# Graph attention followed by multi-head attention: second score terms folded on DVE from the evacuated features, with a fourth feature buffer, more dummy products, later constants and new orders

**Profiler page.** One profiled execution on the slowest core, in us unless ns is written; L12 is line 12 of the kernel. 1 busy time (PEld: TensorE's weight loads), 2 busy tenths in 40 slices (PEclk: granted clock), 3 DMA queues, 4 the chain that ended last, 5 costly groups with the idle time before them and its releaser, 6 DMA issues.

```text
span 173.2 us, 4857 instructions; the slowest of 8 cores (167.7 to 173.2 us)
## 1 busy us (share of the span) xinstructions
PE 154.5 (89%) x1222; PEld 134.6 (78%) x1222; DVE 139.4 (81%) x419; ACT 116.0 (67%) x386; POOL 78.1 (45%) x93
## 2 busy tenths in 40 slices
PE   5956999988599999998989989999999999999760
PEld 2314899977499999988979979798997988897540
DVE  1349848999989985796766899999988999789873
ACT  3224328689569879757757452557999999999900
POOL 0007003743995782672556785842122560044612
PEclk9995589999879999999999999999999999999995
DMA  3899998100000000000000000000000000001112
GB/s 48 220 292 236 269 182 262 47 0 0 6 0 0 2 4 0 2 4 0 4 4 0 0 0 6 0 0 6 2 0 4 2 6 0 4 0 37 61 61 93
DMA packets 5106, 8.05 MB, mean 46 GB/s; under 512 B 468, under 2 KB 3796, under 8 KB 4952
## 3 DMA queue, kind: packets, MB, share of 16 engines
q1 hardware_dynamic: 4736, 7.60, 16.6%
q10 hardware_dynamic: 344, 0.14, 0.4%
HBM read 6.70 MB, written 1.05 MB: 45 GB/s over the span
## 4 chain that ended last, share of the span: by engine, by line
PE 55%; DVE 14%; issue 10%; ACT 9%; DMA 5%; POOL 2%; SPq 1%; DVEq 1%; POOLq 0%; ACTq 0%
DMA e_all<-w_heads 5%; ACT e_all L830 5%; PE psum L529 4%; PE psum L582 4%; PE psum L499 3%; DVE p3t_all L957 3%; PE psum L574 3%; PE psum L500 3%; PE psum L540 3%; PE psum L501 3%; PE psum L541 3%; PE psum L542 3%; PE psum L644 2%; PE psum L561 2%; PE psum L617 2%
## 5 line engine op out<-in xcount | busy, mean ns | idle before, releaser
L1193 POOL TENSOR_TENSOR em_lo<-em_all,em_hi 128x512 fp32r<-128x512 f32 x16 | 21.6, 1353 | 14.7 <-ACT em_hi L745 14.7
L1238 POOL TENSOR_TENSOR rstd<-ve,neg_half 128x1 f32<-128x1 f32 x24 | 14.1, 588 | 28.5 <-DVE ve L1055 28.2
L830 ACT ACTIVATE e_all<-e_all,nb 128x128 f32<-128x128 f32 x64 | 24.9, 405 | 0.0
L540 PE MATMUL psum<-wout_hi,em_lo 128*128 128x258 f32 x64 | 19.2, 300 | 0.9 <-POOL em_lo L1193 0.9
L717 ACT ACTIVATE wh<-psum,one 128x344 f32<-128x344 f32 x24 | 12.7, 543 | 10.5 <-PE psum L501 9.3
L499 PE MATMUL psum<-w_hi,xt_lo 128*128 128x344 f32 x44 | 17.1, 389 | 1.1 <-DVE em_all L1012 0.7
L542 PE MATMUL psum<-wout_hi,em_hi 128*128 128x258 f32 x64 | 18.1, 283 | 0.0
L541 PE MATMUL psum<-wout_lo,em_hi 128*128 128x258 f32 x64 | 18.1, 282 | 0.0
L1175 POOL TENSOR_TENSOR xt_lo<-xt,xt_hi 128x256 fp32r<-128x256 f32 x6 | 5.4, 902 | 25.8 <-ACT xt_hi L710 25.8
L529 PE MATMUL psum<-p1t,wh 128*128 128x128 f32 x128 | 16.4, 277 | 0.4 <-ACT p1t L732 0.2
L529 PEld LDWEIGHTS psum<-p1t,wh 128*128 128x128 f32 x128 | 15.5, 193 | 1.3 <-issue 1.0
(11 more groups left out here) (149 smaller groups left out, 482.4 us busy)
## 6 DMA issues: line engine op xcount, KB each, us to landing
x_all<-w_out SPq DMA_DIRECT2D x1, 1024.0 KB, 13.0
xn<-x SPq DMA_DIRECT2D x1, 1024.0 KB, 18.2
out<-fin SPq DMA_DIRECT2D x8, 128.0 KB, 1.8
ffn_w<-w_ffn SPq DMA_DIRECT2D x1, 768.0 KB, 16.1
tail<-w_attn SPq DMA_DIRECT2D x3, 256.0 KB, 14.8
e_all<-w_heads SPq DMA_DIRECT2D x2, 344.0 KB, 7.6
xt<-x_t SPq DMA_DIRECT2D x1, 512.0 KB, 10.3
e_all<-w_heads SPq DMA_DIRECT2D x1, 336.0 KB, 9.4
```

What stands on the lines that cost most here:

```text
L540: mm(dst, lo, wout_hi[:, t, :], start=(t == 0), stop=False)
L830: last = activation(e3[g % R_E3][:, i, :], e3[g % R_E3][:, i, :], ACT.Exp, bias=nb3[g][:, i:i + 1], accum_out=sum3[g][:, head:head + 1])
L1193: P.tensor_tensor(em_lo[g % R_EL][:, part, :], em[g % R_EM][:, part, :], em_hi[g % R_EL][:, part, :].bitcast(fp32), ALU.subtract).then_inc ...
L1238: P.tensor_tensor(rstd[i][g][:, :], ve[i][g][:, :], neg_half[:, :], ALU.pow).then_inc(s_rstd[i], 1)
```

**Old kernel.**

| | before |
|---|---|
| time, median of 3 | 174.86 us (173.91 to 175.11) |
| profiled execution, its own time | 174.74 us |
| its span on the slowest core | 173.2 us |
| spans of the 8 cores | 167.7 to 173.2 us |
| PE busy | 154.5 us (89%) |
| DVE busy | 139.4 us (81%) |
| ACT busy | 116.0 us (67%) |
| POOL busy | 78.1 us (45%) |
| chain that ended last, by engine | PE 55%, DVE 14%, issue 10%, ACT 9%, DMA 5%, POOL 2% |
| same chain, largest lines of DMA and DVE | DMA `e_all<-w_heads` 5%, DVE `fold_out` (L957) 3% |

**Task.**

```python
# x: [64, 128, 256]; adj: [128, 128] of 0 and 1
def _gat_heads(x, adj, W, a):          # first layer: 4 heads of 256; second: 1 head on the 1024 joined features
    Wh = einsum('bnf,hfo->bhno', x, W)
    f1 = einsum('bhno,ho->bhn', Wh, a[:, :O])
    f2 = einsum('bhno,ho->bhn', Wh, a[:, O:])
    e = f1[:, :, :, None] + f2[:, :, None, :]
    e = where(e > 0, e, 0.01 * e)
    e = where(adj[None, None] > 0, e, -1e9)
    return einsum('bhnm,bhmo->bhno', softmax(e), Wh)

h = elu(_gat_heads(x, adj, W_heads, a_heads))      # joined to [B, N, 1024]
out = elu(_gat_heads(h, adj, W_out[None], a_out[None])[:, 0])
y = relu(out @ w1 + b1) @ w2 + b2 + out
x1 = layernorm(x + layernorm(y) * gamma + beta)
q, k, v = (x1 @ W.T + b, split into 8 heads of 32)
attn = softmax(where(adj == 0, -inf, q k^T / sqrt(32)))
return layernorm(x1 + (attn v) @ Wo.T + bo)
```

**Change tried.**

- `fold_out` is gone, and with it the two extra columns of `W_out`, of its parts, of its column sums and of every `wo` product (258 to 256 columns). ACT's split and POOL's sum of `W_out` wait for its load alone.
- `wo_fold`, new: once a graph's second features have left PSUM, DVE multiplies them by the two halves of `a_out` and adds up each row, 128x256 twice per graph. PE's transpose for the second scores and DVE's score step wait for it.
- The ring of first features has four buffers in place of three; `a_in` and `a_parts` lie in buffers that are first used later.
- PE runs 22 dummy products in place of 16. The constants and `adj` are loaded by the queue of SP, behind the head weights, in place of ACT's queue at the start.
- The orders of all engines and the bank table are new. The cut shows the steps of the start and those around the fold; a row is a step, and its numbers are the places of graphs 0 to 7, or of its parts.

```diff
...
     "tensor": [
         ("warm", (0,)),
-        ("features0", (1, 3, 14, 20, 28, 31, 55, 74)),
-        ("spread_a", (2, 4, 5, 7)),
-        ("features1", (6, 8, 9, 10, 19, 26, 35, 75)),
-        ("features2", (11, 12, 15, 17, 23, 33, 39, 51)),
-        ("scores1", (13, 16, 21, 32, 36, 41, 50, 65)),
...
+        ("features0", (1, 4, 9, 11, 26, 32, 59, 64)),
+        ("spread_a", (2, 3, 5, 8)),
+        ("features1", (6, 7, 10, 15, 21, 24, 58, 76)),
+        ("features2", (12, 13, 16, 18, 23, 30, 36, 50)),
+        ("scores1", (14, 17, 20, 22, 35, 42, 47, 55)),
...
+        ("features_out_a", (39, 44, 52, 61, 70, 80, 92, 98)),
         ("colsum", (40,)),
-        ("features_out_a", (43, 47, 57, 61, 77, 84, 101, 105)),
-        ("features_out_b", (46, 52, 60, 69, 82, 93, 103, 112)),
-        ("scores2", (49, 59, 66, 76, 88, 98, 106, 118)),
...
-        ("values2", (62, 71, 79, 91, 97, 109, 120, 130)),
...
+        ("features_out_b", (41, 48, 56, 69, 73, 82, 95, 108)),
+        ("scores2", (51, 53, 62, 74, 84, 89, 101, 115)),
...
+        ("values2", (67, 77, 90, 94, 104, 107, 116, 134)),
...
     "vector": [
-        ("a_split", (-1,)),
-        ("w_lo0", (0,)),
-        ("x_lo", (1, 3)),
-        ("masks", (2,)),
+        ("x_lo", (0, 2)),
+        ("a_split", (1,)),
+        ("w_lo0", (3,)),
         ("w_lo1", (4,)),
         ("fold_heads", (5, 6, 7, 8)),
         ("fold_split", (9,)),
-        ("masks_late", (10,)),
-        ("fold_out", (11, 21, 24, 27)),
-        ("lin1", (12, 15, 20, 30, 35, 38, 52, 68)),
...
-        ("wo_out", (46, 57, 62, 74, 85, 99, 122, 142)),
-        ("lin2", (49, 58, 66, 81, 89, 104, 125, 147)),
...
+        ("masks", (10,)),
+        ("masks_late", (11,)),
+        ("lin1", (12, 14, 18, 24, 31, 39, 46, 65)),
...
+        ("wo_out", (41, 47, 61, 74, 81, 91, 107, 130)),
+        ("wo_fold", (43, 48, 62, 76, 83, 93, 110, 133)),
+        ("lin2", (50, 52, 64, 79, 90, 95, 115, 141)),
...
     "scalar": [
-        ("x_hi", (0, 2, 4, 7, 13, 16, 20, 41)),
-        ("w_hi", (1, 3, 6)),
-        ("wh_out0", (5, 9, 14, 24, 34, 44, 72, 82)),
-        ("wh_out1", (8, 10, 19, 29, 32, 46, 68, 85)),
-        ("wh_out2", (11, 12, 17, 25, 37, 43, 53, 64)),
-        ("wo_hi", (15, 23, 30, 36)),
...
+        ("x_hi", (0, 2, 7, 9, 15, 19, 27, 45)),
+        ("w_hi", (1, 3, 4)),
+        ("wh_out0", (5, 6, 11, 25, 33, 41, 68, 78)),
+        ("wh_out1", (8, 10, 13, 20, 32, 50, 66, 84)),
+        ("wo_hi", (12, 17, 22, 26)),
+        ("wh_out2", (14, 16, 18, 21, 34, 47, 49, 60)),
...
     "gpsimd": [
-        ("x_lo_rest", (0, 1, 3, 4, 5, 15)),
-        ("w_lo2", (2,)),
-        ("wo_lo", (6, 8, 9, 12)),
...
-        ("wout_sum", (10,)),
...
+        ("w_lo2", (0,)),
+        ("x_lo_rest", (1, 2, 4, 5, 6, 19)),
+        ("wout_sum", (3,)),
...
+        ("wo_lo", (8, 9, 11, 12)),
...
 BANKS = {
-    "as": (1, 0, 3, 4),
-    "wh0": (0, 2, 4, 5, 2, 0, 7, 3),
-    "wh1": (1, 5, 0, 1, 4, 3, 6, 6),
...
+    "as": (1, 2, 4, 0),
+    "wh0": (0, 3, 1, 3, 3, 2, 2, 0),
+    "wh1": (5, 3, 2, 2, 2, 0, 4, 1),
...
-WARM = 16
+WARM = 22
...
         def sem(name):
...
-        R_XT, R_WH, R_E1, R_P1T, R_EM, R_E2, R_P2T, R_GAT = 4, 3, 3, 2, 2, 3, 2, 4
+        R_XT, R_WH, R_E1, R_P1T, R_EM, R_E2, R_P2T, R_GAT = 4, 4, 3, 2, 2, 3, 2, 4
...
-        a_in, sel_in = sb("a_in", [GH, 2 * F]), sb("sel_in", [LOW + GH, GH])
-        a_parts, sel = sb("a_parts", [LOW + GH, 2 * F], fp32r), sb("sel", [LOW + GH, GH], fp32r)
+        sel_in, sel = sb("sel_in", [LOW + GH, GH]), sb("sel", [LOW + GH, GH], fp32r)
...
-        wout_sum, colsum = sb("wout_sum", [128, F2]), sb("colsum", [128, F2])
+        wout_sum, colsum = sb("wout_sum", [128, F]), sb("colsum", [128, F])
...
-        wout_hi, wout_lo = sb("wout_hi", [128, HT, F2], fp32r), sb("wout_lo", [128, HT, F2], fp32r)
+        a_in = em_all[0:GH, 0, 0:2 * F]
+        a_parts = em_hi[0][0:LOW + GH, 0:2 * F // N, :].rearrange("p t n -> p (t n)")
+        wout_hi, wout_lo = sb("wout_hi", [128, HT, F], fp32r), sb("wout_lo", [128, HT, F], fp32r)
...
-        x1_all = sb("x1_all", [128, HT * F2])
+        x1_all = sb("x1_all", [128, HT * F])
...
-        wout = x1_all[:, :].rearrange("p (t o) -> p t o", o=F2)
+        wout = x1_all[:, :].rearrange("p (t o) -> p t o", o=F)
...
         def quads(flat):
...
+        fold_junk = p3t_all[:, 1, 4 * N:].rearrange("p (j o) -> p j o", o=F)
...
-        s_spread, s_fold, s_foldout, s_bvo = (
-            sem(n) for n in ("a_spread_mm", "folded_split", "fold_out_quarters_ready", "bv_projected_mm"))
+        s_spread, s_fold, s_wofold, s_bvo = (
+            sem(n) for n in ("a_spread_mm", "folded_split", "second_scores_folded", "bv_projected_mm"))
...
             load_x(2, 2, 4, x_t2)
             load_w(1, w_heads1)
             load_w(2, w_heads2)
+            sp.dma_start(const[:, :], consts).then_inc(s_const_in, 16)
+            sp.dma_start(adj_i[:, :], adj).then_inc(s_adj, 16)
             load_x(3, 4, 8, x_t3)
-            sp.dma_start(wout[:, :, 0:F], w_out).then_inc(s_wout, 16)
+            sp.dma_start(wout[:, :, :], w_out).then_inc(s_wout, 16)
             sp.dma_start(ao_rows[:, :, :], rows_a.unsqueeze(0).to_broadcast([128, 2, F])).then_inc(s_ao, 16)
             sp.dma_start(ffn_w[:, :, :, :], w_ffn).then_inc(s_ffn, 16)
             sp.dma_start(bias[:, :, :], bias_rows.unsqueeze(0).to_broadcast([128, 2, F])).then_inc(s_bias, 16)
...
                 pe.wait_ge(s_emlo[half], g + 1)
-                dst = (tile("wo", g) if half else take("wo", g))[:, 0:F2]
+                dst = (tile("wo", g) if half else take("wo", g))[:, 0:F]
...
                     mm(dst, lo, wout_hi[:, t, :], start=(t == 0), stop=False)
...
             def scores2(g):
-                pe.wait_ge(*read_out("wo", g))
+                pe.wait_ge(s_wofold, g + 1)
...
                 pe.wait_ge(s_ones, 3)
                 pe.wait_ge(s_wsum, 3)
-                mm(take("cs", 0)[:, 0:F2], one[:, :].to_broadcast([128, 128]), wout_sum[:, :], start=True,
+                mm(take("cs", 0)[:, 0:F], one[:, :].to_broadcast([128, 128]), wout_sum[:, :], start=True,
...
             def transpose_x1(g):
...
             def exp_h(g, b):
...
                 act.wait_ge(s_htmm[b], g + 1)
+                wait_once(act, s_spread, GH)
...
             def w_out_high(i):
-                act.wait_ge(s_foldout, i + 1)
+                wait_once(act, s_wout, 16)
...
             def colsum_out(_):
                 act.wait_ge(s_csmm, 1)
-                activation(colsum[:, :], tile("cs", 0)[:, 0:F2], ACT.Copy).then_inc(bank_of("cs", 0), 1)
+                activation(colsum[:, :], tile("cs", 0)[:, 0:F], ACT.Copy).then_inc(bank_of("cs", 0), 1)
...
             def exp2(g):
                 act.wait_ge(s_nm2, g + 1)
...
             def p3t_out(g, half):
                 act.wait_ge(s_p3tmm[half], g + 1)
...
+                if g % R_P3T == 1 and half == 1:
+                    wait_once(act, s_wofold, GRAPHS)
...
             act.dma_start(a_in[:, :], a_heads).then_inc(s_asel, 16)
             act.dma_start(sel_in[:, :], a_select).then_inc(s_asel, 16)
-            act.dma_start(const[:, :], consts).then_inc(s_const_in, 16)
-            act.dma_start(adj_i[:, :], adj).then_inc(s_adj, 16)
             act.wait_ge(s_ones, 4)
...
                 V.tensor_tensor(w_lo[:, :, HF:WC], w_fold[:, :, :], w_hi[:, :, HF:WC].bitcast(fp32),
...
-            def fold_out(part):
-
-                if part == 0:
-                    dve.wait_ge(s_wout, 16)
+            def wo_fold(g):
+
+                if g == 0:
                     dve.wait_ge(s_ao, 16)
-                dve.wait_ge(*read_out("as", 2 + part % 2))
-                if part >= 2:
-
-                    dve.wait_ge(s_foldout, part - 1)
-                for t in range(part * HT // 4, (part + 1) * HT // 4):
-                    for j in range(2):
-                        last = V.scalar_tensor_tensor(out=products[:, (2 * t + j) % 8, :], in0=wout[:, t, 0:F], scalar=1.0,
-                                                      in1=ao_rows[:, j, :], op0=ALU.mult, op1=ALU.mult,
-                                                      accum_out=wout[:, t, F + j:F + j + 1])
-                last.then_inc(s_foldout, 1)
+                dve.wait_ge(*read_out("wo", g))
+                for j in range(2):
+                    last = V.scalar_tensor_tensor(out=fold_junk[:, j, :], in0=wh2[:, g, 0:F], scalar=1.0,
+                                                  in1=ao_rows[:, j, :], op0=ALU.mult, op1=ALU.mult,
+                                                  accum_out=wh2[:, g, F + j:F + j + 1])
+                last.then_inc(s_wofold, 1)
...
             def wo_out(g):
...
                 dve.wait_ge(s_womm, g + 1)
...
                     dve.wait_ge(*read_out("cs", 0))
-                V.tensor_tensor(wh2[:, g, :], tile("wo", g)[:, 0:F2], colsum[:, :], ALU.subtract).then_inc(bank_of("wo", g), 1)
```

(104 more changed lines are left out.)

**Forecast.** Before about 60 us it took a late start, then DVE, as the bound: 174.9 - 1 - 1.5 - 2 + 1 = 171.4 us, less some tenths for fourth buffer and orders: 171.0 us, range 167.5 to 175.0.

**Outcome.** Run time went down by 4.5%.

| | before | after |
|---|---|---|
| time, median of 4 | 174.54 us | 167.13 us |
| profiled execution, its span | 173.2 us | 165.3 us |
| spans of the 8 cores | 167.7 to 173.2 us | 161.9 to 165.3 us |
| granted clock of the 8 cores, mean of the span | 0.950 to 0.996 | 0.982 to 0.999 |

The changed kernel is faster: ratio 0.9547, interval 0.9466 to 0.9629, 7.4 us by the medians. That is about twice the 3.9 us of the forecast, and outside its range at the lower end. The ratio leaves out the run of the changed kernel that took 168.1 us, over 1.5% above the fastest, and the medians count it.

What follows compares the result with a forecast made beforehand.

Steps and rivals of the forecast that it cites:

- The step that failed: 30 to 60 us: W_out's folds leave DVE, second features begin earlier; 2 of PE's 3.5 us idle time come back.
- some tenths for the new orders: Whole kernel: the fourth buffer and the new orders may give some tenths more, taking 171.4 to 171.0 us.
- The start: Before about 20 us: own spread banks and longer dummy products give 1 us for PE's wait, 1.5 us for full clock.
- the mis-sized term: PE from 30 to 60 us: 2 us expected back of its 3.5 us of idle time.
- The half of the step that goes by DVE's time: 30 to 60 us: 16 folds of W_out, 8.6 us of DVE, leave the crowded stretch; part of the 2 us.
- The fold's new price: 100 to 120 us, DVE crowded: two graphs' folds come through, about 1 us net added; elsewhere hidden where other graphs fill PE.
- The way to the other side: Five graphs' folds, 1 us each, land where DVE sets the pace; 177.4 us; chance of over 1% slower 0.09.
- The forecast's rival: Between second features and scores: PE waits for per-graph folds, start returns only 2.5 us; 177.4 us, slower chance 0.09.

**Why the forecast had the way right and less than the size.**

The forecast was 171.0 us, 3.9 us of gain, with a range from 167.5; 167.13 us was measured, a gain of 7.4 us. The forecast had the way and the stretches right. The step that failed is one term of its sum: 2 us for the stretch from 30 to 60 us, with some tenths for the new orders beside it. That stretch gave 4 to 5 us, and the fold and the new orders together 4.5 us at the end.

**The main cause.** The gain has two parts. With the start alone changed (constants loaded later, a bank of its own for the second spread product, DVE's first steps in another order, 22 dummy products in place of 16) the kernel took 171.6 us, 3.0 us off. The other 4.5 us come from the fold and the new orders (with their banks and the fourth buffer), which work only together. Four kernels with the changed start show it: old fold and old orders 171.6 us, new fold in the old orders 183.5 us, old fold in the new orders 177.1 us, both new 167.1 us. Each of the two alone loses, 11.9 and 5.5 us; together they gain 4.5 us. The fold off W_out frees a chain (fold on DVE, split on ACT and POOL, sum on POOL, then the low part of the first ELU, which stands behind them in POOL's order), and the new orders use it: POOL's sum starts at 18.1 us in place of 43.4, the first second features at about 44 us in place of 54, and PE is busy 29.6 of 30 us between 30 and 60 us, where it was busy 26.5 (29.3 to 29.6 and 25.7 to 26.5 over the eight cores). With the fold put back on W_out in the new orders the sum started at 44.3 us, PE waited 3.8 us for POOL at one place and was busy 21.9 of those 30 us; its other 4.3 us of idle time there were waits for DVE and ACT, so the wait at the end of the chain is about half, and the rest is not separated.

**The start: right in kind, and in size within a microsecond.** 2.5 us were given, 1 for a wait of 3.17 us and 1.5 for products at the full clock; 3.0 us were measured. After the change PE is busy 9.89 of the 10 us from 10 to 20 us, and the granted clock from 10 to 20 us is 1.00 on all eight cores, the 2.4 GHz level; before, PE idled 3.17 us, and the clock was 0.50, the 1.2 GHz level, from 15 to 20 us. One core of the kernel before kept the full clock there; its span was 167.7 us, and those of the other seven were 170.8 to 173.2 us. The forecast said that ACT frees a bank late, and left out why: ACT stood 3.22 us waiting for the load of the second head weights, and the evacuation came behind it. Those weights now come earlier, because the constants and `adj` no longer load beside them. With those two loads back at the start of the changed kernel ACT's split of the weights began 1.5 us later by the median of the cores, and the kernel took 168.75 us, 1.6 us more, with intervals that just overlap.

**The stretch from 30 to 60 us: the mis-sized term.** The forecast took back 2 us of PE's 3.5 us of idle time, for the folds that leave DVE there and for second features that begin earlier. 3.15 us came back on the profiled core (26.47 to 29.62 us busy). The forecast also left out the clock that went with the idle time: 0.91 of full speed over 40 to 60 us before, 1.00 after, which is by estimate 0.09 x 20 = 1.8 us more. So the stretch gave about 5 us on this core and on the two others with the low clock, the three slowest. On the other five, which had the full clock, 3.7 to 4.0 us of idle time came back. The half of the step that goes by DVE's time failed in its mechanism too: with the fold alone changed, in the old orders, DVE was busy 25.00 us there in place of 28.94, and PE 26.21 in place of 26.47. The time came back only where the new orders let the second features start 10.5 us earlier (43.7 in place of 54.2 us); with the fold alone they came 2.6 us earlier. Part of it is spent again in the new hole of 20 to 30 us, below.

**The fold's new price: about what was given, and not where it was said.** 1 us was given for two graphs' folds in the crowded stretch from 100 to 120 us. With the two products per graph replaced by one small copy the kernel took 166.0 us, 1.1 us less, within noise of nothing. In the changed kernel the folds run from 51 to 101 us, so only the last graph's lies in that stretch; that the sizes agree is luck.

**The way to the other side was real.** The forecast's rival, that each graph's fold stands between its features and its scores and PE waits for it, is what happens in the old orders, and dearer than its 177.4 us: 186.4 us with the fold alone, and PE waiting 4.7 us for it. The new orders avoid it: they put more of PE's steps between a graph's second features and the transpose of its scores (five to eleven places, where it was three to seven), and no wait of PE on the fold is left. The forecast treated the new orders as worth some tenths; with the start and the fold changed and the old orders kept the kernel took 183.5 us, 8.8 us more than before and 11.9 us more than with the start alone.

**What stays open.** The fourth feature buffer and the orders were not tried apart: the new order of ACT evacuates the fourth graph's features ahead of a step that the first graph's values need (places 20 to 25 against 28), and with three buffers the first would wait for the second for ever. The parts of the start were not tried apart either, nor the time of DVE and the chain behind the fold. Nor was the best place of the fold in the old orders looked for: it stood right behind the evacuation, and of the 11.9 us a part may be owed to that place. The same holds for the places of the split and the sum when the fold went back on W_out. The two losses show that fold and orders depend on each other, not how small either loss could be made.

**What to carry to other kernels.**

Where a setup step feeds a chain over several engines, price its removal by when the end of that chain can move, and look there for idle time and for the clock lost with it; the step's own busy time (here 8.6 us) says little. When work moves from a shared setup into each item's path, the order of the other engines has to give it room: the same move was worth +11.9 us in one order and -10.0 us in the other. An item counted as "the new orders" in a diff is not a rounding term when the rest of the diff changes what waits for what.

**What the runs showed of the hardware that was not expected.**

DVE instructions were held for the length of an instruction of POOL (GpSimd). Two mask steps took 0.20 and 0.22 us before, when POOL was idle or nearly so; after the change they run beside POOL's sum of W_out. DVE's rows of the timeline after, then POOL's:

```profile
18.11 2.39 DVE L911 TENSOR_SCALAR gat_mask_off<-gat_mask 128x128 bf16<-128x128 bf16 x1
...
20.62 1.34 DVE L919 TENSOR_SCALAR linked<-adj_i 128x128 f32<-128x128 int32 x1
```

```profile
18.05 2.39 POOL L1209 TENSOR_TENSOR p3t_all<-x_all 128x1024 f32<-128x1024 f32 x1 [2.69 <-DMA x_all<-w_out]
20.59 1.29 POOL L1211 TENSOR_TENSOR p3t_all<-p3t_all 128x512 f32<-128x512 f32 x1
```

Each ends within 0.1 us of the POOL instruction beside it. DVE is 3.3 us late by it ahead of the first scores, and PE waits 2.55 us for these, until 25.25 us, with the clock at 0.66 from 25 to 30 us on this core. Where POOL's sum was not beside them, with the fold back on W_out, the same two steps took 0.20 and 0.22 us on all eight cores:

```profile
18.42 0.20 DVE L908 TENSOR_SCALAR gat_mask_off<-gat_mask 128x128 bf16<-128x128 bf16 x1
...
18.81 0.22 DVE L916 TENSOR_SCALAR linked<-adj_i 128x128 f32<-128x128 int32 x1
```

In the changed kernel DVE was held twice on four cores: PE waited 2.2 to 2.6 us there, and their spans are the four longest, 163.2 to 165.3 us. On the other four it was held once; PE waited 0.8 to 1.2 us, and the spans are 161.9 to 162.6 us. So the changed kernel seems to pay for its early sum, by some 2 us between the medians of the two groups. No run moved the masks away, so it is not shown how much of it the end would give back. The Trainium skill, "SBUF — State Buffer", section "Who interferes with whom", says that a DVE instruction in a two-port mode contends with GpSimd: whoever issues first gets the shared ports for the whole instruction, and the other fully blocks. The rows agree: DVE started 0.06 and 0.03 us behind POOL. The same section says that a DVE instruction with two SBUF inputs contends with a GpSimd instruction that reads SBUF. The fold, which reads two SBUF tiles, agrees: its instructions took 0.41 us at the shortest and 1.49 us at the longest in the changed kernel, the longest beside a low part of ELU on POOL:

```profile
62.44 1.49 DVE L957 SCALAR_TENSOR_TENSOR p3t_all<-wh,ao_rows 128x256 f32<-128x256 f32 x1
```

```profile
62.27 1.37 POOL L1194 TENSOR_TENSOR em_lo<-em_all,em_hi 128x512 fp32r<-128x512 f32 x1
```

With the fold alone changed its mean was 729 ns, and five of the sixteen took 1.15 to 1.52 us, each with POOL at work beside it.

The order of loads at the start weighed more than their bytes let expect: two small transfers, the constants and `adj`, about 0.13 MB together, put the second head weights 1.5 us later by the median of the cores (2 us on the slowest ones, split at 12.04 us in place of 10.06 us), while the DMA engines moved 200 to 300 GB/s, at which 0.13 MB would be some 0.5 us.
